# Projecting the attention rows by Wo in two full-depth matmuls a pair of heads

**Profiler page.** The page is one execution under the profiler, slowest core; times in us unless marked ns, Lnnn a source line. Parts: engine busy times, 40 slices in busy tenths (PEclk is TensorE's granted clock), DMA queues, the critical chain, the costliest instruction groups (busy, mean ns, idle before and its releaser), DMA issues. The chain is left out here.

```text
span 2646.0 us, 38312 instructions
## 1 busy us (share of the span) xinstructions
PE 2432.4 (92%) x13376; PEld 1953.0 (74%) x13376; DVE 1561.4 (59%) x3293; ACT 1274.0 (48%) x2111; POOL 1116.6 (42%) x1504
## 2 busy tenths in 40 slices
PE   6989999999999999999999999999999999999944
PEld 5777778787777868777787877778787877778733
DVE  2465756657575655757566565756656575755611
ACT  2435363635546364554636354463635445363620
POOL 2112534435363444535344453535444353534442
PEclk8999999999999999999999999999999999999967
DMA  4623344353424434342433434253343424343131
GB/s 131 197 85 73 93 115 121 106 129 109 106 76 122 118 108 122 110 115 66 130 114 110 119 109 118 65 136 112 109 120 107 120 87 113 105 114 101 40 81 48
DMA packets 185573, 281.70 MB, mean 106 GB/s; under 512 B 30639, under 2 KB 101423, under 8 KB 184359
## 3 DMA queue, kind: packets, MB, share of 16 engines
q1 hardware_dynamic: 164423, 252.40, 30.2%
q0 software_dynamic: 20960, 26.85, 7.6%
HBM read 184.59 MB, written 161.68 MB: 131 GB/s over the span
## 5 line engine op out<-in xcount | busy, mean ns | idle before, releaser
L1023 PE MATMUL dense<-w_g,x2T 128*128 128x512 f32 x1536 | 389.9, 404 | 59.8 <-DVE x2T L1441 43.8
L650 POOL TENSOR_SCALAR vep<-mv 128x1 f32<-128x1 f32 (+1 forms) x262 | 50.8, 194 | 828.9 <-DVE mv L1314 819.0
L1023 PEld LDWEIGHTS dense<-w_g,x2T 128*128 128x128 f32 x1536 | 288.9, 192 | 142.9 <-issue 53.1
L1023 PE MATMUL dense<-xT,w_q 128*128 128x512 f32 x1536 | 385.8, 400 | 3.4 <-ACT q_phase L873 1.9
L1023 PE MATMUL dense<-w_v,xT 128*128 128x512 f32 x1536 | 375.0, 397 | 12.0 <-ACT v_rows L914 12.0
L1023 PEld LDWEIGHTS dense<-w_v,xT 128*128 128x128 f32 x1536 | 281.8, 188 | 71.8 <-ACT v_rows L914 15.3
L1023 PEld LDWEIGHTS dense<-xT,w_q 128*128 128x128 f32 x1536 | 280.2, 189 | 67.1 <-ACT q_phase L873 8.1
L682 POOL DMA_INDIRECT x_rows<-q_phase,sidx x128 | 200.7, 1568 | 296.6 <-ACT q_phase L873 153.6
L1023 PE MATMUL dense<-xT,w_k 128*128 128x512 f32 x1152 | 288.4, 399 | 19.9 <-DVE dtmp L1425 19.9
L1023 PEld LDWEIGHTS dense<-xT,w_k 128*128 128x128 f32 x1152 | 210.7, 190 | 77.6 <-DVE dtmp L1425 34.8
L1553 DVE SCALAR_TENSOR_TENSOR k_pairs<-dense,bk_c,k_pairs 64x512 fp32r<-64x512 f32 x192 | 143.9, 750 | 169.4 <-ACT k_pairs L941 167.0
(11 more groups left out here) (123 smaller groups left out, 4277.3 us busy)
## 6 DMA issues: line engine op xcount, KB each, us to landing
stage<-in_x SPq DMA_DIRECT2D x128, 256.0 KB, 2.9
q_rows<-q_phase SPq DMA_DIRECT2D x128, 256.0 KB, 2.4
x<-x_rows SPq DMA_DIRECT2D x128, 256.0 KB, 2.8
out<-x SPq DMA_DIRECT2D x128, 256.0 KB, 2.0
prob<-x_rows SPq DMA_DIRECT2D x64, 256.0 KB, 3.1
q_phase<-x_rows SPq DMA_DIRECT2D x64, 256.0 KB, 2.7
row_b<-x_rows SPq DMA_DIRECT2D x16, 256.0 KB, 6.2
zero_rows<-x SPq DMA_DIRECT2D x2, 1024.0 KB, 6.1
```

The costliest lines, as they stand in the source:

```text
L1023: m = mm(dst, l, r, start=(n == 0), stop=(n == len(todo) - 1))
```

**Timings so far.**

| what | value |
|---|---|
| median of 3 runs | 2651.41 us (2647.06 to 2654.91) |
| the profiled execution's own time, and its span | 2647.77 us, 2646.0 us |
| TensorE matmul busy | 2432.4 us (92%) |
| VectorE busy | 1561.4 us (59%) |
| ScalarE busy | 1274.0 us (48%) |
| GpSimd busy | 1116.6 us (42%) |
| mean granted TensorE clock | 0.980 |
| TensorE's waits for VectorE's `dtmp` (L1425) | 24.5 us in 47 waits |
| VectorE idle ahead of the Fourier sum (L1448) | 144.3 us, 128 times |
| preparing Wo, once: ScalarE copy, VectorE subtraction | 1.9 us, 2.3 us |

**Task.**

```python
attn = softmax(einsum('bhud,bhld->bhul', Q_top, K) * scale)   # U = 45 chosen queries a head
ctx_top = einsum('bhul,bhld->bhud', attn, V)
ctx = broadcast_to(V.mean(axis=2, keepdims=True), (B, H, L, dk))
ctx = ctx.at[bidx, hidx, top_idx].set(ctx_top)                # all other rows keep the mean of V
x = x + (ctx.transpose(0, 2, 1, 3).reshape(B, L, H * dk) @ Wo.T + bo)
```

**Modification.** Before, the high and the low part of Wo are two tensors of `[128, 4, 512]`, and a pair uses 64 partitions of each. Now one tensor of `[128, 8, 512]` holds for each pair the high part of its 64 rows on one half of the partitions and the low part on the other half; even and odd pairs have the halves the other way round. `delta` is written on both halves of the partitions, so each of its two parts is cast or subtracted twice, and its buffers alternate with each pair instead of every second one. A pair is projected by two matmuls over 128 partitions: the high part of `delta` against both parts of Wo, and the low part against both, so the product low-low is now computed too. Preparing Wo takes two instructions on ScalarE and two on VectorE instead of one and one.

```diff
--- before.py
+++ after.py
@@ -127,7 +127,9 @@
             return ctx.enter_context(nc.semaphore(name))
 
 
-        W = {n: sb(f"w_{n}", [P, 2, CT, D], F32R) for n in ("q", "k", "v", "o")}
+        W = {n: sb(f"w_{n}", [P, 2, CT, D], F32R) for n in ("q", "k", "v")}
+
+        wo_pairs = sb("wo_pairs", [P, NP_, D], F32R)
         fin = early("fourier_w", [P, 2, CT, D], F32)
         W["g"] = sb("w_g", [P, 2, CT, D], F32R)
         xT = sb("xT", [P, 2, CT, L], F32R)
@@ -776,7 +778,13 @@
 
             def weight(n):
                 act.wait_ge(weight_in, 16 * (n + 1))
-                nc.scalar.activation(W["kqvo"[n]][:, HI], wstage(), ACT.Copy).then_inc(weight_hi, 1)
+                if n < 3:
+                    m = nc.scalar.activation(W["kqv"[n]][:, HI], wstage(), ACT.Copy)
+                else:
+                    for e in range(2):
+                        r_ = slice(64 * e, 64 * e + 64)
+                        m = nc.scalar.activation(wo_pairs[r_, e:NP_:2, :], wstage()[r_], ACT.Copy)
+                m.then_inc(weight_hi, 1)
 
             def hi_of_turn(u, dst, done):
                 act.wait_ge(turn_full, u.full_at)
@@ -1115,11 +1123,10 @@
 
             def project_rows(i, p, u):
 
-                g, r_ = p // 2, slice(64 * (p % 2), 64 * (p % 2) + 64)
                 pe.wait_ge(*u.free)
                 pe.wait_ge(delta_ready, i * NP_ + (p + 1))
-                for n, (a, b) in enumerate(((HI, HI), (HI, LO), (LO, HI))):
-                    m = mm(u.bank[0:HW, :], delta[r_, g % 2, a, :], W["o"][r_, b, g, :], start=(n == 0), stop=(n == 2))
+                for a in (HI, LO):
+                    m = mm(u.bank[0:HW, :], delta[:, p % 2, a, :], wo_pairs[:, p, :], start=(a == HI), stop=(a == LO))
                 m.then_inc(dense_full, 1)
 
             def x2_turn(j, t, u):
@@ -1352,10 +1359,17 @@
                     bn1(0, n)
 
             def weight(n):
-                w = "kqvo"[n]
                 dve.wait_ge(weight_hi, n + 1)
-                v.tensor_tensor(W[w][:, LO], prob[:, :, :].rearrange("p a (b n) -> p (a b) n", n=D),
-                                W[w][:, HI].bitcast(F32), ALU.subtract).then_inc(weight_lo, 1)
+                staged = prob[:, :, :].rearrange("p a (b n) -> p (a b) n", n=D)
+                if n < 3:
+                    w = "kqv"[n]
+                    m = v.tensor_tensor(W[w][:, LO], staged, W[w][:, HI].bitcast(F32), ALU.subtract)
+                else:
+                    for e in range(2):
+                        r_, to = slice(64 * e, 64 * e + 64), slice(64 - 64 * e, 128 - 64 * e)
+                        m = v.tensor_tensor(wo_pairs[to, e:NP_:2, :], staged[r_], wo_pairs[r_, e:NP_:2, :].bitcast(F32),
+                                            ALU.subtract)
+                m.then_inc(weight_lo, 1)
 
             up, down = slice(1, FH - 1), slice(D - 1, D // 2, -1)
 
@@ -1420,13 +1434,16 @@
 
             def delta_of(i, p, u):
 
-                g, r_ = p // 2, slice(64 * (p % 2), 64 * (p % 2) + 64)
+                e = p % 2
+                r_, to = slice(64 * e, 64 * e + 64), slice(64 - 64 * e, 128 - 64 * e)
                 dve.wait_ge(dense_full, u.full_at)
                 v.tensor_tensor(dtmp[r_, :], u.bank[r_, 0:HW], cst[r_, C_DMASK:C_DMASK + HW], ALU.mult).then_inc(dtmp_ready, 1)
                 dve.wait_ge(dtmp_ready, i * NP_ + (p + 1))
-                v.tensor_copy(delta[r_, g % 2, HI, :], dtmp[r_, :]).then_inc(delta_hi, 1)
+                v.tensor_copy(delta[r_, e, HI, :], dtmp[r_, :])
+                v.tensor_copy(delta[to, e, HI, :], dtmp[r_, :]).then_inc(delta_hi, 1)
                 dve.wait_ge(delta_hi, i * NP_ + (p + 1))
-                v.tensor_tensor(delta[r_, g % 2, LO, :], dtmp[r_, :], delta[r_, g % 2, HI, :].bitcast(F32),
+                v.tensor_tensor(delta[r_, e, LO, :], dtmp[r_, :], delta[r_, e, HI, :].bitcast(F32), ALU.subtract)
+                v.tensor_tensor(delta[to, e, LO, :], dtmp[r_, :], delta[r_, e, HI, :].bitcast(F32),
                                 ALU.subtract).then_inc(delta_ready, 1)
 
             def bn2(j, t):
```

**After the run.** Run time went down by 0.55%.

With the change the kernel takes 2637.32 us (median of 5 runs, 2634.60 to 2641.19) against 2652.39 us before (5 runs, 2647.06 to 2654.91): 15.1 us less, ratio 0.9945 with a 95% interval of 0.9928 to 0.9961. The profiled execution after took 2641.19 us, the longest of its five, with a span of 2639.4 us and a granted clock of 0.975.

The account below looks back on a forecast made before the run. The prediction took TensorE, busy for 92% of the span, to set the time where the change acts. Savings of 35 us, less 4 for VectorE and 2 for preparing Wo, gave 29 us, about 2622 us, range 2605 to 2640 us.

Parts of the forecast that it names:

- TensorE's own order of work sets the time: Where the change acts, TensorE is busy for 92% of the span and its order decides when the next group starts.
- two full-depth matmuls (128 partitions) in place of three half-depth ones (64) save 0.36 us a pair: Rows' projection: three half-depth matmuls take 0.86 us, two full-depth about 0.50; 0.36 us a pair, 46 us over 128 pairs.
- The way by which only 0.27 us a pair would be saved: Rows' projection: if the bank sets the half-depth spacing, 0.27 us a pair is saved, time about 2631 us; no chance given.
- pairs 0 and 1 of each batch, in the steps with key projections, give nothing: Key matmuls behind the rows already wait 0.69 us for VectorE; finishing sooner lengthens that, so 2 of 8 pairs save nothing.
- pairs 6 and 7 save like the others: End of each batch: both pairs counted among the 6 of 8 that save 0.36 us each.
- The sum of a batch: Per batch, 6 pairs by 0.36 us; over 16 batches 35 us.
- VectorE's 59 us fill gaps, with 4 us taken off: One more cast (212 ns) and subtraction (249 ns) a pair, behind dtmp: nearly all of 59 us fills gaps, 4 us charged.
- the way to a slower kernel by 59 us: VectorE's 0.46 us a pair delay reciprocals and low parts TensorE needs: near 2675 us; slower by over 0.3% had chance 0.04.
- writing a `delta` buffer again after two pairs adds no wait: Reuse after two pairs, not four, costs nothing: TensorE has read pair p-2 before it ends the context of pair p.
- preparing Wo costs 2 us: Wo's preparation doubles from 1.9 and 2.3 us, of which 2 us may show.

**Why the prediction was half right.**

The forecast was 2622 us, 29 us less than before; the kernel took 2637.32 us, 15.1 us less than the 2652.39 us of before. **The gain comes from TensorE's shorter projection of the rows, and it is half of the forecast mainly because the end of each batch gives back almost 0.9 us: the second query projection of the next batch then waits for a copy that waits for a scatter.** With a third buffer for the projected rows, which takes this wait away, the changed kernel took 2623.71 us, 24.8 us less than the kernel before on the same chip, and 15 batches took 12.6 us less than with the change alone; the same buffer in the kernel before brought nothing (ratio 1.0001). The rest of what is missing is in the preparation of Wo, which costs 4 to 6 us and not 2.

- **That TensorE's own order of work sets the time.** True inside a batch, wrong at its end, and this is the step that failed: for the wait of a query projection on the copy of the last pair's rows the sum had no term. It looked only at waits right behind the rows and never asked which other chain ends close by. Before, the copy of pair 7's rows started 1.04 us ahead of the query group that needs its bank, where 0.65 us are needed: 0.39 us of slack in a middle batch, 0.2 to 0.6 us at all ends of a batch behind the first. From the last transposes ahead of pair 5's rows, the change makes TensorE about 0.8 us shorter up to that group, and the scatter's data took 5.32 us from its start to the copy instead of 4.78. Together they make a new wait of 0.9 us in nearly every batch, recorded as 10.6 us in 15 waits and seen in the distance between the two query groups (3.19 to 4.06 us). Why the scatter takes longer is open.
- **That two full-depth matmuls (128 partitions) in place of three half-depth ones (64) save 0.36 us a pair.** Too small where nothing waits: the step of pair 4 went from 4.30 to 3.71 us, 0.59 us. Only 0.32 lies in the group, where two full-depth matmuls took 0.54 us and not 0.50; the prediction missed the 0.17 us ahead of it and the 0.10 us behind it, which a half-depth group costs between full-depth ones. With two half-depth matmuls in place of three the step took 4.09 us, so one matmul fewer is 0.21 and the depth is 0.38. The Trainium skill, page TensorEngine Tiling (Array Packing), section Key Properties, says that changing the tiling mode drains TensorE. The 0.17 us in which the weight loads idle ahead of the half-depth group, gone at full depth, would fit it; that they are such a drain no run here shows.
- **The way by which only 0.27 us a pair would be saved, if the spacing came from the bank and not from the depth.** It fell: two half-depth matmuls took 0.63 us to the next start and two of full depth 0.54 us, with the same bank, and the whole step gained 0.59 us. (A third of the 0.86 us of three is 0.29 and not 0.27 us, which gives about 2630 us instead of 2631 us.)
- **That pairs 0 and 1 of each batch, in the steps with key projections, give nothing.** Right, and short by one: pair 2 gives nothing either. The key subtraction of the last of these steps still holds up VectorE in the next, where the matmuls of the second layer (the Fourier group) wait 0.67 us for VectorE's mask (`dtmp`) instead of 0.27. TensorE's wait for the mask rose from 24.5 to 41.1 us.
- **That pairs 6 and 7 save like the others.** They stand together at the end of the batch, and pair 7 now waits 0.3 us for VectorE to read the bank of the last Fourier group, the 12 matmuls of the second layer. From that Fourier group to the first query group TensorE took 4.66 us before and 4.33 us after, 0.33 us for both instead of 0.72.
- **The sum of a batch.** Forecast: 6 pairs by 0.36, 2.16 us. In the middle batch of the trace: 0.61 at pair 3, 0.59 at pair 4, 0.40 at pair 5, 0.33 at pairs 6 and 7 and 0.09 in the query group behind them, 2.02 us, which is near by luck, as fewer pairs saved more each. Then 0.96 us are given back ahead of the second query group. The mean over 15 batches is 1.15 us.
- **That VectorE's 59 us fill gaps, with 4 us taken off.** That they fill gaps is right, and even the 4 us are too much. Without the second cast and subtraction the kernel kept its time (ratio 0.9943, against 0.9945 with them) and the step of pair 4 its length (3.70 against 3.71 us), and the way to a slower kernel by 59 us fell with it.
- **That writing a `delta` buffer again after two pairs adds no wait.** Right: ahead of its first write of `delta` VectorE idles 4.4 us in the whole run, as before.
- **That preparing Wo costs 2 us.** Too small: 4 to 6 us in the profiled executions. Two copies on ScalarE and two subtractions on VectorE take 3.8 and 4.6 us where one and one took 1.9 and 2.3. They stand ahead of VectorE's last split of the Fourier matrix, and in both kernels the first query projection starts 0.2 us behind that split. So TensorE idles 5.85 us instead of 1.51 in front of the projection, which then takes 5.46 us instead of 3.01, with a granted clock of 0.66 between 110 and 120 us where it was 1.00 before. From the group of matmuls ahead of it (L1100, L1108) to the first index table, the three kernels with the new preparation took 74.8 to 75.8 us and the four with the old one 70.2 to 70.7 us. The index table of the changed kernel came 8.9 us later in all; the other 3.3 us stand ahead of the preparation, where more of the time was spent at the low clock (0.66 from 80 to 90 us, against 1.00 before), and a kernel with the old preparation (two half-depth matmuls and the third buffer) lost as much there.

Around the first query projection, timelines before and then after:

```profile
99.28 2.29 DVE L1357 TENSOR_TENSOR w_o<-prob,w_o 128x2048 fp32r<-128x2048 f32 x1 [1.11 <-ACT w_o L779]
99.33 3.60 PE L1100 MATMUL score<-prob,xn 128*128 128x512 f32 x8
...
104.44 3.01 PE L1023 MATMUL dense<-xT,w_q 128*128 128x512 f32 x12 [1.51 <-issue]
```

```profile
102.64 3.60 PE L1108 MATMUL score<-prob,xn 128*128 128x512 f32 x8
...
104.51 4.59 DVE L1370 TENSOR_TENSOR wo_pairs<-prob,wo_pairs 64x2048 fp32r<-64x2048 f32 x2 [3.03 <-ACT wo_pairs L786]
...
112.08 5.46 PE L1031 MATMUL dense<-xT,w_q 128*128 128x512 f32 x12 [5.85 <-issue]
```

The first 169 us, before and then after: the stretch, its length, busy us of each engine, granted clock, DMA share, GB/s.

```profile
0.00:169.00 169.00, 138.25 (x648) 113.81 (x648) 78.69 (x159) 58.90 (x107) 28.73 (x68) 0.95 0.51 161
```

```profile
0.00:169.00 169.00, 138.26 (x623) 114.08 (x624) 72.76 (x148) 58.38 (x103) 29.69 (x68) 0.89 0.51 161
```

**What to carry to other kernels.**

When work is taken off the engine that sets the time, list the chains that end just ahead of its next groups with their slack, the copies that wait for a DMA above all: here 0.39 us of slack was all that stood ahead of a new wait, and one more buffer turned a gain of 15 us into one of 25. Cost a group by the distance from the group before it to the group behind it, not by its own matmuls alone: a short group of another depth also costs time at both its edges. Work added to an engine with gaps can be free, even 59 us of it, if it stands behind what the others wait for; 4.2 us of work added once, ahead of what TensorE waits for, cost 4 to 6 us.

**What the runs showed of the hardware.**

- A group of half-depth matmuls between groups of full depth cost 0.17 us ahead of its first matmul and about 0.10 us behind it. Two half-depth matmuls took 0.63 us to the next start and two of full depth 0.54 us.
- A matmul of 128 x 512 in fp32r is recorded with about 0.4 us, but a stream of them starts one every 0.24 us, so 128 matmuls fewer are not 50 us less.
- The scatter of pair 5 took 4.6 to 5.0 us from its start to that of the copy that waits for it in all batches but the first and last before, 4.6 to 5.0 us also with two half-depth matmuls, from the fourth end of a batch on, and 5.1 to 5.5 us after, with or without VectorE's second cast and subtraction. The transfers behind it come closer after the change (the output's 1.3 to 1.4 us behind its start instead of 1.7 to 1.8); whether it meets one of them was not tried.
- TensorE's granted clock changes between 2.4 and 1.2 GHz in the first 169 us. Its mean there was 0.89, 0.93 and 0.89 of full speed in the three kernels with the new preparation of Wo, and 0.95, 0.95, 0.95 and 0.92 in the four with the old one. Behind an idle of 5.85 to 5.97 us the first query projection took 4.5 to 5.5 us in the three, behind one of 1.51 to 1.60 us it took 3.0 us in the four.
- An earlier idle of TensorE, near 80 us, of 2.8 to 3.1 us in these kernels, was followed by either: the 12 matmuls behind it took 3.0 us in four of the profiled executions and 5.4 us in three.
